# Order of the first rows of an attention block, place of the softmax scaling, and place of the q and k biases

## The diff under test

Three things are changed. S, B and the VectorE conditioning of rows 0 and 1 of the next block, and the transposes of rows 0, stand between the rows X1, X2 and X3 of the last product; for the first block they stand ahead of the blocks (`ahead`). The mix groups at the start of a block and two value products move behind them, and the transposes of the last head's probabilities move ahead of one output product. The probabilities are scaled by the inverse sums on VectorE, in one operation with the mask of nodes that have edges. The biases of q and k are kept as columns and added by ScalarE (high half) and VectorE (low half) at move out; their eight bias matmuls of a block go, and two of the six bias loads.

```diff
-    o = ln("a", 0) + ln("a", 1) + [("Ta", 0)] + ln("a", 2) + [("Ta", 1), ("v", 0)] + ln("a", 3)
-    o += [("Ta", 2), ("v", 1), ("Ta", 3)]
-    o += [("q", 0), ("k", 0), ("v", 2)] + scores(0) + [("q", 1), ("k", 1)]
+    o = [("Ta", 1)] + ln("a", 2) + ln("a", 3) + [("v", 0), ("v", 1), ("Ta", 2), ("Ta", 3), ("v", 2)]
+    o += [("q", 0), ("k", 0), ("v", 3)] + scores(0) + [("q", 1), ("k", 1)]
...
-    o += [("M", m) for m in range(KT)] + [("X", t) for t in range(NT)]
-    return o
+    o += [("M", m) for m in range(KT)] + [("X", 0), ("X", 1)]
+    if last:
+        return o + [("X", 2), ("X", 3)]
+    return o + ln("a", 0) + [("X", 2)] + ln("a", 1) + [("Ta", 0), ("X", 3)]
```

ScalarE:

```diff
                 def query(h):
-                    hi(("q", h), qk_h[:, 0, :])
+                    hi(("q", h), qk_h[:, 0, :], ACT.Identity, bias=column_bias(0, h))
...
-                def scale_probs(h):
-
-                    act.wait_ge(rden_ready, i * (2 * HEADS) + (2 * h + 2))
-                    pr = probs_of[h % 2]
-                    for j in range(NT):
-                        a.activation(pr[:, j, :], pr[:, j, :], ACT.Copy, scale=rden[:, h % 2, j:j + 1]).then_inc(probs_ready, 1)
```

VectorE:

```diff
-                def inverse_sums(h):
-
-                    n = i * (2 * HEADS) + (2 * h + 1)
+                def scaled(h):
+
+                    pr = probs_of[h % 2]
                     dve.wait_ge(exp_ready, i * 16 + (4 * h + 4))
                     v.reciprocal(rden[:, h % 2, :], rsum[:, h % 2, :]).then_inc(rden_ready, 1)
-                    dve.wait_ge(rden_ready, n)
-                    v.tensor_tensor(rden[:, h % 2, :], rden[:, h % 2, :], hasedge[:], ALU.mult).then_inc(rden_ready, 1)
+                    dve.wait_ge(rden_ready, i * HEADS + (h + 1))
+                    for j in range(NT):
+                        v.tensor_scalar(pr[:, j, :], pr[:, j, :], rden[:, h % 2, j:j + 1], hasedge[:, j:j + 1], ALU.mult, ALU.mult
+                                        ).then_inc(probs_ready, 1)
...
                     masked(h)
+                    scaled(h)
                     mean_value(h - 1)
-                    inverse_sums(h)
...
+            dve.wait_ge(ct_stored, 32)
+            conditioned(ahead, ahead.base, "a", 0, 8)
             block_input_stats(NT - 1)
-            dve.wait_ge(ct_stored, 32)
+            conditioned(ahead, ahead.base, "a", 1, 9)
+            low(ahead, ahead.base, ("Ta", 0), HI_AHEAD, yT_l[:, :, 0:P], yT_h[:, :, 0:P])
...
                         stats_of(i * 8 + (16 + t), "X", t)
+                        if t in (1, 2):
+                            conditioned(T, b, "a", t - 1, i * 8 + (15 + t))
+                        if t == 2:
+                            transposed("a", 0)
```

TensorE:

```diff
-                condition("a", 0)
-                condition("a", 1)
-                mix_in_block(2)
-                transpose_rows("a", 0)
-                condition("a", 2)
-                transpose_rows("a", 1)
+                pe.wait_ge(tile_taken, b - 1)
+                transposes(bank_of(("Ta", 1)), [cols(yp, 1, k) for k in range(KT)]).then_inc(tile_ready, 1)
+                for t in range(2, NT):
+                    condition(T, b, "a", t, i * 2 + 1)
+                pe.wait_ge(tile_taken, b)
                 w = weight(0)
                 value(0, w)
-                condition("a", 3)
-                transpose_rows("a", 2)
+                mix_in_block(1)
                 value(1, w)
-                transpose_rows("a", 3)
+                transpose_rows(T, b, "a", 2)
                 mix_in_block(1)
+                transpose_rows(T, b, "a", 3)
+                mix_in_block(1)
+                value(2, w)
                 done(("Ta", NT - 1))
                 wq, wk = weight(1), (wh[2], wl[2])
                 query_key(0)
-                value(2, w)
+                value(3, w)
...
-                for t in range(2):
-                    outs[t] = begin(n1, b, ("o", t))
-                    part(outs[t], [bias_to_rows(3, brow)] + head(t, 0) + head(t, 1), first=True)
+                outs[0] = begin(T, b, ("o", 0))
+                part(outs[0], [bias_to_rows(3, brow)] + head(0, 0) + head(0, 1), first=True)
+                probs_T(HEADS - 1)
+                outs[1] = begin(T, b, ("o", 1))
+                part(outs[1], [bias_to_rows(3, brow)] + head(1, 0) + head(1, 1), first=True)
                 done(("PV", HEADS - 2))
                 for t in range(2):
                     part(outs[t], head(t, 2))
-                probs_T(HEADS - 1)
...
-                    last.then_inc(tile_ready, 1)
+                    end.then_inc(tile_ready, 1)
+                    if not last and t in (1, 2):
+                        condition(T, b, "a", t - 1, i * 2 + 3)
+                    if not last and t == 2:
+                        transpose_rows(T, b, "a", 0)
```

More of the change, by code:

```diff
@@ L36 @@
 VECS = 5
+COLUMN_BIASES = ("bq", "bk")
 HEADS = 4
@@ L43 @@
 BASES = 30
+VEC_ROWS = (VECS + len(COLUMN_BIASES) * BLOCKS) * KT
 QUADS = 4
@@ L81, in bank, with l1_order @@
         return self.banks[name] if self.banks else self.at[name] % RING
-def l1_order():
+def l1_order(last):
     ln = lambda s, t: [("S" + s, t), ("B" + s, t)]
@@ L120, in program @@
         n0.banks = {n: (j + 4) % RING for n, j in n0.at.items()}
-        order1 = l1_order()
-        n1 = Tiles(order1, n0.end)
+        ahead = Tiles([("Sa", 0), ("Ba", 0), ("Sa", 1), ("Ba", 1), ("Ta", 0)], n0.end)
+        order1 = l1_order(False)
+        n1 = Tiles(order1, ahead.end)
+        n1.banks = {n: (j + ahead.n) % RING for n, j in n1.at.items()}
         assert n1.n % RING == 0 and (n0.bank(n0_names[-1]) + 1) % RING == 0
         PER = n1.n
+        n1_last = Tiles(l1_order(True), n1.base + (BLOCKS - 1) * PER)
+        n1_last.banks = {n: (j + ahead.n) % RING for n, j in n1_last.at.items()}
         n2 = Tiles([("T", t) for t in range(4)] + [("A", k, t) for k in range(STEPS + 1) for t in range(4)],
-                   n1.base + BLOCKS * PER)
+                   n1_last.end)
         n3 = Tiles([("T", t) for t in range(4)]
@@ L136, in program @@
         hi0, e = highs([n for n in n0.at if n[0] in ("T", "V", "Y", "G", "U") or n[:2] == ("H", 0)], 0)
[L137 to L141, removed]
+        HI_AHEAD = e
+        HI1 = e + 1
+        with_high = lambda order: {n: j for j, n in enumerate(n for n in order if n[0] in ("Ta", "v", "q", "k", "PT", "PV", "Tb", "M"))}
+        hi1, hi1_last = with_high(order1), with_high(n1_last.at)
+        PERH = len(hi1)
+        hi2, e = highs([n for n in n2.at if n[0] == "T" or n[1] < STEPS], HI1 + (BLOCKS - 1) * PERH + len(hi1_last))
         hi3, e = highs([n for n in n3.at if n[0] in ("T", "Z") or (n[0] == "R" and n[1] == 0)], e)
@@ L175, in program @@
         bgl = sb("bgl", [P, KT, 2], F32R)
+        bias_columns = sb("bias_columns", [P, len(COLUMN_BIASES), BLOCKS * KT])
         ge = sb("ge", [P, 2 * NT])
@@ L415, in last_use @@
                 i, j = divmod(w - W1, 6)
-                return n1.base + i * PER + n1.at[(("v", "q", "k", "o", "M", "X")[j], 3)]
+                T = n1_last if i == BLOCKS - 1 else n1
+                return n1.base + i * PER + T.at[(("v", "q", "k", "o", "M", "X")[j], 3)]
             if w == W2:
@@ L485, in _ @@
             small(vec_rows[(VECS - 1) * KT:VECS * KT, :], l0["b_gcn"][0, :].rearrange("(k p) -> k p", p=P))
+            for j, name in enumerate(COLUMN_BIASES):
+                at = (VECS + j * BLOCKS) * KT
+                small(vec_rows[at:at + BLOCKS * KT, :], l1[name].rearrange("i (k p) -> (i k) p", p=P))
             vecs = [l0["b_mlp"][0:1], l0["b_gcn"][1:2], l0["b_mlp"][1:2]]
@@ L537, in load_biases @@
             def load_biases(i):
-                for j, name in enumerate(("bv", "bq", "bk", "bo", "m_b1", "m_b2")):
+                for j, name in ((0, "bv"), (3, "bo"), (4, "m_b1"), (5, "m_b2")):
                     sp.dma_start(braw[2 * j:2 * j + 2, :], l1[name][bass.ds(i, 1)].broadcast_to([2, D])
@@ L928, in block_highs, with hi, column_bias @@
             def block_highs(i, last):
+                T = n1_last if last else n1
                 b = i * PER + n1.base
-                def hi(name, out, func=ACT.Copy):
-                    high(n1, b, name, out, func)
+                def hi(name, out, func=ACT.Copy, **kw):
+                    high(T, b, name, out, func, **kw)
+                def column_bias(j, k):
+                    return bias_columns[:, j, bass.ds(i * KT + k, 1)]
                 def hwi(j):
@@ L941, in after @@
                 def after(name):
-                    return b + (n1.at[name] + 1)
+                    return b + (T.at[name] + 1)
                 def exps(h):
@@ L957, in query @@
                 def query(h):
-                    hi(("q", h), qk_h[:, 0, :])
+                    hi(("q", h), qk_h[:, 0, :], ACT.Identity, bias=column_bias(0, h))
                 def key(h):
-                    hi(("k", h), qk_h[:, 1, :])
```

(152 more changed lines are left out.)

22 lines of the change are left out of this document (10 added, 12 removed).

## What the kernel has to compute

```python
for i in range(NUM_BLOCKS):
    y = _cond_layer_norm(x, cond, s1_w[i], s1_b[i], b1_w[i], b1_b[i])
    y = _sparse_attention(y, src, dst, wq[i], bq[i], wk[i], bk[i], wv[i], bv[i], wo[i], bo[i])
    x = x + y
    y = _cond_layer_norm(x, cond, s2_w[i], s2_b[i], b2_w[i], b2_b[i])
    y = jax.nn.relu(y @ m_w1[i] + m_b1[i]) @ m_w2[i] + m_b2[i]
    x = x + y
...
xn = (x - mu) * jax.lax.rsqrt(var + EPS)
return xn * (1.0 + scale) + bias
...
q = (x @ wq + bq).reshape(N, H, Dh) * Dh ** (-0.5)
k = (x @ wk + bk).reshape(N, H, Dh)
v = (x @ wv + bv).reshape(N, H, Dh)
```

## Where the time went without the edit

| what | value |
|---|---|
| median of 3 runs | 917.57 us (917.15 to 920.54) |
| profiled execution, its own time | 917.34 us |
| its span | 915.6 us |
| TensorE busy | 856.8 us (94%) |
| VectorE busy | 534.4 us (58%) |
| ScalarE busy | 433.9 us (47%) |
| GpSimd busy | 229.3 us (25%) |
| one scaling of a probability tile on ScalarE (L979), 128x512 | 709 ns median |
| one VectorE scalar operation of 128x512 elsewhere (L1299) | 480 ns mean |

### Its profile

How to read it: one execution, slowest core, us unless ns; L and a number is a source line. 1 busy time by engine, 2 the same in 40 slices (tenths; PEclk the granted TensorE clock), 3 DMA queues, 4 the chain that set the end, 5 groups by cost and what they waited for, 6 DMA issues and landing times. The chain is left out here.

```text
span 915.6 us, 14428 instructions
## 1 busy us (share of the span) xinstructions
PE 856.8 (94%) x4318; PEld 656.3 (72%) x4319; DVE 534.4 (58%) x1172; ACT 433.9 (47%) x712; POOL 229.3 (25%) x253
## 2 busy tenths in 40 slices
PE   5999789998699999999998999999999799999998
PEld 3666556676477786778686786967778576888886
DVE  7999988668644467444755555664447737320210
ACT  4999883234447613377223575234771324330210
POOL 4000042036502233310444022350223414222200
PEclk9999999999799999999999999999999999799899
DMA  8999734433733455334536343453446484020100
GB/s 187 208 215 271 198 88 115 119 100 101 195 86 104 136 133 166 86 101 135 130 116 173 98 144 90 142 145 82 111 127 185 122 238 106 12 92 1 47 11 35
DMA packets 37803, 113.29 MB, mean 124 GB/s; under 512 B 5892, under 2 KB 6424, under 8 KB 30076
## 3 DMA queue, kind: packets, MB, share of 16 engines
q1 hardware_dynamic: 20572, 79.02, 35.8%
q10 hardware_dynamic: 17184, 33.69, 10.9%
HBM read 105.35 MB, written 7.34 MB: 123 GB/s over the span
## 5 line engine op out<-in xcount | busy, mean ns | idle before, releaser
L676 POOL TENSOR_TENSOR wl<-wraw,wh 128x512 fp32r<-128x512 f32 x140 | 179.4, 1315 | 445.9 <-ACT wh L753 426.4
L1754 PE MATMUL ring<-ohs,ohd 128*128 128x512 f32 x312 | 79.9, 409 | 6.5 <-DVE ohs L1299 6.5
L1754 PEld LDWEIGHTS ring<-ohs,ohd 128*128 128x128 f32 x312 | 59.2, 195 | 31.4 <-issue 18.7
L1277 DVE SCALAR_TENSOR_TENSOR ohd<-iota,dstT,vals 128x256 fp32r x156 | 70.0, 482 | 5.6 <-issue 3.8
L753 ACT ACTIVATE wh<-wraw 128x2048 fp32r<-128x2048 f32 x35 | 66.8, 1907 | 4.6 <-DMA wraw<-in_L_gnn_root 4.6
L1111 DVE TENSOR_TENSOR qk_l<-ring,qk_h 128x512 fp32r<-128x512 f32 x32 | 21.7, 690 | 77.0 <-ACT qk_h L778 77.0
L778 ACT ACTIVATE yT_h<-ring 128x512 fp32r<-128x512 f32 x32 | 19.1, 598 | 87.9 <-PE ring L1670 87.9
L802 ACT ACTIVATE ohs<-iota,minus_srcT 128x512 fp32r<-128x512 f32 x78 | 52.3, 713 | 13.9 <-PE ring L1754 7.7
L1670 PE MATMUL ring<-ident,yp 128*128 128x128 f32 x256 | 36.4, 281 | 19.8 <-DVE yp L1461 18.4
L1670 PEld LDWEIGHTS ring<-ident,yp 128*128 128x128 f32 x256 | 29.2, 143 | 34.6 <-DVE yp L1461 27.9
L1681 PE MATMUL mix_ps<-quad,att_shift 120*32 120x512 f32 x384 | 50.8, 612 | 3.4 <-DMA quad<-in_L_gnn_basis 3.4
(11 more groups left out here) (382 smaller groups left out, 2218.3 us busy)
## 6 DMA issues: line engine op xcount, KB each, us to landing
quad<-in_L_gnn_basis SPq DMA_DIRECT2D x60, 960.0 KB, 8.3
wraw<-in_L_gnn_m_w ACTq DMA_DIRECT2D x8, 1024.0 KB, 5.3
mix_scratch<-mixed SPq DMA_DIRECT2D x128, 32.0 KB, 3.5
wraw<-in_L_gnn_wv ACTq DMA_DIRECT2D x4, 1024.0 KB, 5.6
wraw<-in_L_gnn_wq ACTq DMA_DIRECT2D x4, 1024.0 KB, 5.3
wraw<-in_L_gnn_wk ACTq DMA_DIRECT2D x4, 1024.0 KB, 5.5
wraw<-in_L_gnn_wo ACTq DMA_DIRECT2D x4, 1024.0 KB, 5.5
wraw<-mix_scratch ACTq DMA_DIRECT2D x4, 1024.0 KB, 5.6
```

Of the source, the lines that this page charges most:

```text
L676: last = g.tensor_tensor(wl[s][:, k, :], wraw[s][:, k, :], wh[s][:, k, :].bitcast(F32), ALU.subtract)
L1277: return v.scalar_tensor_tensor(out, at.unsqueeze(1).broadcast_to([P, 4, HALF]), dstT[:, e], vals[:, e, :].rearrange("p a b -> p (a b)").u ...
L1754: last = te.matmul(ring[:, banks[b], :], ohd[:, s, b, :], ohs[:, s, :], start=False, stop=False)
```

## Timing with the edit

Change in run time: +0.95%.

The changed kernel takes 926.34 us (median of six runs, 923.38 to 930.19) beside 917.67 us for the kernel before (six runs, 916.98 to 920.54). The ratio is 1.0095, with a 95% interval of 1.0063 to 1.0126: slower by 8.7 us, where 12.7 us less had been forecast.

The account below looks back on a forecast made before the run. TensorE, busy for 94% of the span, was taken to bound the kernel. Terms: 7.4 (bias products) + 4.5 (boundaries) + 2.8 (q waits) - 2 (last head) = 12.7 us off 917.6, that is 905 us; range 899 to 912.

Parts of the forecast that it names:

- must still be done later: net about 1.5 us: Block boundary: value product starts about 3 us earlier, less 1.9 us of mix groups; 4.5 us gained over three boundaries.
- should be filled by mix work: TensorE's 0.76 us wait before the first q product, filled by mix work and a value product: 0.7 us, four times, 2.8 us.
- The bias products: q and k in the four attention blocks: 32 bias products, 0.23 us apart, leave TensorE's queue, saving 7.4 us.
- The move-outs keep their length: Move-outs of q and k, which now add the bias, were claimed to take no longer than before.
- The boundary and the wait at q: Between blocks, 1.5 us net gained three times (4.5 us); before the first q product, 0.7 us four times (2.8 us).
- The entry: First block's 10.58 us TensorE wait: rows 0 come some 2 us earlier, but the 1.9 us mix pair no longer fills: zero.
- The last head: Last head's transposes come after one partial product instead of four, so some wait may open: 2 us lost over four blocks.
- The rival: VectorE blocks on exponentials; TensorE waits 1.5 us a head, 24 us over 16 heads, near 927 us; slower by over 0.5%: 0.04.

## Looking back

### Why the prediction was wrong

**The main cause.** Mix groups are short TensorE products that prepare weights for the last part of the model and were used to fill TensorE's idle time. The first three of a block stood as two at its start and one 13 us after them (357.03 and 370.03 us); the change put them closely behind the first value products. The third needs a basis load of 960 KB that can only be issued once the first group has left its buffer, and that takes about 8 us to arrive. TensorE had been asking for it 11.7 us after the issue; now it asked after 5.0 us. It waited 2.65 to 3.06 us in each of four blocks, which raised its waits for basis loads by 11.3 us, and behind three of the four waits its granted clock fell to 0.50. With that third group moved behind the first q and k products the kernel took 907.79 us, and with its load cut to a quarter 908.63 us, where the changed kernel took 926.34 us. The wait and what hangs on it cost some 18 us, twice the 8.7 us by which the change is slower: without them the change is a gain of 10 us.

**The step that failed.** The prediction said that the mix groups "must still be done later: net about 1.5 us", and that the wait in front of the first q product "should be filled by mix work". It counted a mix group as TensorE work that can stand anywhere, and did not ask when its data would be there. The sum had no term for a wait for such a load. In the trace of before there was one, of 3.4 us, outside the blocks; inside them the slack was small, and it could be read: issue at 358.35, use at 370.03, and 8.3 us to landing (the median of the 60 basis loads) leave 3.4 us. The change took 6.7 us of the distance and the wait was 2.99 us.

**What the clock added.** In the profiled runs the changed kernel's span is 15.2 us longer than that of the kernel with the third group moved, and 16.6 us from the first transposes of the blocks on, where the changed run was 1.35 us ahead. (That lead is not the work of the moved group: in the other run's profiled execution the clock was at 0.72 between 184 and 190 us, ahead of the blocks, where the changed kernel had 1.00.) The load waits make 11.3 of these 16.6 us. For the other 5.3 us the clock rows fit: the missing share of the clock between 374 and 378, 498 and 506, and 622 and 628 us adds up to some 6.5 us of full-speed time. That the rest is all clock is worked out, not shown by a run. It also fits the spread: the runs of the changed kernel at a mean clock of 0.957 to 0.959 are 5 to 7 us longer than the one at 0.966. The Trainium skill, "TensorE: Matmul & The Clock Gate", section "HAM oscillation — how this bites in real kernels", describes the same chain, a wait for a DMA in front of a tile whose matmuls then start at the lower clock; the trace agrees, with value matmuls of 0.80 and 0.63 us behind the 2.99 us wait. The forecast had no term for it.

**The bias products.** Forecast: 32 products of 0.23 us, 7.4 us. The count of matmuls fell by 32. Their part was not timed alone. "The move-outs keep their length" missed by a little, off the path: VectorE's move-out of q and k went from 690 to 749 ns in the mean and ScalarE's from a median of 584 to 690 ns; those of before that followed a wait took up to 598. The Trainium skill, "ScalarE: Activation LUTs", section "What ACT_TABLE_LOAD costs", has each per-partition pointer operand of an activation add about 93 ns; here the bias column added 92 to the 598.

**The boundary and the wait at q.** Forecast: 1.5 us net for each of three boundaries, and 0.7 us in each block for the wait in front of the first q product. Between the kernel before and the one with the third group moved, a block from one head-1 mix group to the next fell from 122.59 us (267.46 to 390.05) to 119.16 us (272.30 to 391.46), 3.43 us; the next two fell by 3.46 and 2.81. The forecast terms of a full block (1.85 for biases, 1.5 for the boundary, 0.7 for the wait at q, less 0.5) give 3.55. So for full blocks the sum was about right once the load wait is away, about 1 us too high over the three. What each term gave was not timed alone. The waits of 2.9 us in front of q are gone; new ones of 0.8 us in total stand in front of the transposes at the boundary.

**The entry.** Forecast: zero. The step that missed is the value product, not the rows. In the kernel with the third group moved, the transposes of rows 0 did come 2.1 us earlier, counted from the conditioning matmuls ahead of the wait (11.4 us behind them instead of 13.5). But the first value product stands behind the transposes of rows 1, for which TensorE waited another 1.41 us, and behind two more conditioning matmuls, at the lower clock. It started 16.6 us after those first conditioning matmuls (224.71 to 241.28) instead of 16.1 (223.68 to 239.79). The two mix groups (1.9 us) had still to be done and one conditioning pair (0.5 us) was ahead, so the entry lost 1.9 us. With the 1 us of the full blocks this is a little more than the distance between the forecast gain of 12.7 us and the 10.3 us gained without the load wait (918.08 to 907.79 us).

**The last head.** Forecast: 2 us lost. Measured: waits of 0.74 to 0.84 us, 3.1 us in all where 1.4 us of waits for scaled probabilities had been: 1.7 us.

**The rival.** The named way to end slower was VectorE blocking in its queue on the exponentials, so that TensorE waits 1.5 us a head, 24 us in all, and the kernel ends near 927 us. The direction came true and the number is close to the 926.34 us measured, but that is luck, since the mechanism did not come true. TensorE's waits for scaled tiles were 3.1 us in all. With VectorE's work unchanged and only the third mix group moved the kernel took 907.79 us, and with the scaling and the place of the inverse sums put back as before it took 942.68 us, 16 us more than the changed kernel.

### What to carry to other kernels

Filler work that stands in a gap has a schedule of its own: before it is moved, work out for each piece when its input load is issued (what must leave the buffer first), how long that load takes, and when the piece is now wanted. A double-buffered stream needs at least the load's time between a buffer's release and its next use, not merely two buffers; the Trainium skill's first page, "Trainium Kernel Development and Optimization", asks under "Best Practices" to double-buffer and overlap DMA with compute, and here two buffers in turn ran without a wait at 11.7 us of distance and waited some 3 us at 5.0. And when a good change comes out slower, look for a group of waits that was not there before: one moved line turned 926.3 us into 907.8.

### What the runs showed of the hardware

A TensorE wait of about 3 us costs more than itself, and not the same each time: behind 2.99 us the clock was low until 378 us, behind 3.06 us until about 504 us, while behind 2.65 us in the first block it stayed full. The length of the wait does not decide it: with the scaling put back on ScalarE, a load wait of 2.96 us in the first block left the clock full, and one of 2.65 us in the last block had it fall to 0.92 and 0.91 in the two stretches of 10 us from 630 us on.

At the entry to the blocks, after a wait of 10.4 to 12.4 us, the clock is at 0.50 in every kernel here, so that work placed directly behind that wait runs slowly: four conditioning matmuls took 2.06 us there and 1.17 us at the next boundary.

The landing time of the basis load fell with its size, but less than in proportion: in one run the 56 loads of 960 KB had a median of 8.4 us and the four of 240 KB one of 3.9 us.
